# One iteration's order of a decoder layer's attention loop: rotation first, value products in two parts, seven probability slots

## The chip, the cores and the metric

The kernel runs on one core of a Trainium2 chip. The metric is the device time of one execution in microseconds; a program that runs on this core alone has no other core to wait for. Its engines work through one queue each, in the order in which the program issues to them: PE (TensorE, matmuls into PSUM), DVE (VectorE), ACT (ScalarE), POOL (GpSimd) and SP (which issues DMAs). They wait for one another only on semaphores.

## The reference

One decoder layer on x of 2 x 512 x 1024: causal self attention with 32 query heads and 8 key heads of 32 columns and rotary embedding, then a product with a quantised context, then a fixed point linear layer.

```python
q = (x @ Wq).reshape(b, t, N_HEADS, HEAD_DIM).transpose(0, 2, 1, 3)
k = (x @ Wk).reshape(b, t, N_KV, HEAD_DIM).transpose(0, 2, 1, 3)
v = (x @ Wv).reshape(b, t, N_KV, HEAD_DIM).transpose(0, 2, 1, 3)
q = _apply_rope(q, cos, sin)   # concatenate([x1 * c - x2 * s, x1 * s + x2 * c])
k = _apply_rope(k, cos, sin)
scores = einsum('bhqd,bhkd->bhqk', q, repeat(k)) / sqrt(HEAD_DIM)   # causal mask
attn = softmax(scores); ctx = einsum('bhqk,bhkd->bhqd', attn, repeat(v))
x = x + ctx @ Wo
x = x + matmul(fake_quant(layernorm(x)), fake_quant(ctx_4096))
x = x + q8_8_linear(layernorm(x), weight, bias)
```

The result has to be nearly that of f32, so the kernel splits each f32 operand into a high and a low f16 part ("high parts", "low parts") and multiplies the parts.

## The kernel before

A first stage (up to 147 us) normalises and transposes x, splits the weights, projects keys, values and the first tiles of queries and rotates them. The rotated tiles go through DRAM (`rope_scratch`) into the stacks `kstack` and `qstack`. The last stage (from 460 us) holds the rest of the output projection, the context product and the fixed point layer. The change lies in the attention loop between them.

The loop has 16 iterations G, one for each of 2 batches x 8 key heads; an iteration has 4 query heads. Iterations 0 to 7 are called the first half below, 8 is a seam, 9 to 15 are the second half. An iteration does this:

- **The scores, transposed** (`scores_t`, L1224 and L1226): for head j, 8 matmuls into the three PSUM banks `st_ps`. There is one such buffer, so the next one waits for exp (`e_done`). Matmuls run over 1,280 columns of scores and 4 x 128 of mask.
- **exp** (L521, ACT) reads the buffer into `ebuf`, and **p_high** (L527, ACT) writes the f16 high part into a slot. **p_low** writes the low part: on DVE (L800) for head 0 of iterations 0 to 8, on POOL (L1092) for all others. The slots for both parts are a ring over the heads, and p_high waits on `pv_done` until the values of the head that had the slot are done.
- **The maxima for the next iterations**: score units (`scores`, L1205 and L1207, PE) into two alternating banks, each reduced by DVE (L785). A unit's matmuls wait until the unit two places before is reduced (`s_max`). Iteration G works on units 5 to 10 of group G+1 (steps 0 to 5) and 0 to 4 of group G+2 (steps 6 to 10). After step 5 DVE splits the maxima into two f16 parts (`split_max`, L793 and L795), PE transposes them (`max_transpose`, L1214) into bank NUM, ACT copies the row (`max_row`, L515) and SP sends it (`maxima`, L361) into `qstack`, where the next iteration's first scores_t reads it.
- **The values of the iteration before** (`values(G - 1)`, L1243, PE): five products of 16 matmuls, two for the softmax denominators in bank DEN, three for the numerators in bank NUM, with column tiles of 32. DVE then normalises them (`heads_norm`, L805 to L814: transpose, reciprocal, transpose, multiply), ACT makes the high part (`ot_high`, L531), POOL the low part (`ot_low`, L1096).
- **Filler**: in each iteration eight steps of three 128x512 matmuls. Up to iteration 7 they project a further query tile (L1163), later they are the output projection of batch 0 (L1294). Their bank is FILL. The query tile is copied from FILL into `qtile` in SBUF by ACT (`q_copy`, L551), and DVE rotates it from there (`rotate`, L774 to L776), late in the iteration; POOL adds (L1084) and makes the low part (L1088), ACT the high part (L467).
- In the second half ACT turns two context tiles into bytes (`ctx`, L543) and DVE subtracts their zero point (L872); `wo_add` (L819) takes an output chunk out of FILL.

All orders are written out by hand, one list of calls for each engine. `max_transpose(G + 1)` also waits for `o_norm` of heads_norm(G - 1), whose numerators lie in the bank that it writes. The same holds in both programs.

Of the kernel before, what the change touches and what calls it, by code (L numbers as in the profile page):

```python
# [23 lines left out]
F16 = mybir.dt.float16  # L24
# [6 lines left out]
P = 128  # L31
# [10 lines left out]
SLOTS = 6  # L42
# [22 lines left out]
def build(nc, x, ctx_in, wq, wk, wv, wo, s1, z1, s2, z2, ffn_wt, ffn_b, rope_t, ident_t, half_t, out):  # L65
# [10 lines left out]
    with ExitStack() as es:  # L76
# [31 lines left out]
        more = sb("more", [P, 2 * 2 * SCORES], F16)  # L108
# [17 lines left out]
        osum = wkvf[:, 3072:3584]  # L126
        p_slots = [(s1reg, 2560), (s1reg, 3840), (wkvf, 0), (wkvf, 1792)]
        ppair = [region[:, at:at + SCORES].bitcast(F16).rearrange("p (s n) -> p s n", s=2) for region, at in p_slots]
        ppair += [more[:, 2 * SCORES * i:2 * SCORES * i + 2 * SCORES].rearrange("p (s n) -> p s n", s=2) for i in range(2)]

        def ph(head):
            return ppair[head % SLOTS][:, 0, :]

        def pl(head):
            return ppair[head % SLOTS][:, 1, :]

# [5 lines left out]
        qtile = wkvf[:, 1280:1792]  # L142
# [41 lines left out]
        q_out = sem("q_out")  # L184
# [242 lines left out]
        def _(act):  # L427
# [277 lines left out]
        def _(dve):  # L705
# [174 lines left out]
            for G in range(NG):  # L880
                g = G - KV
                maxes(G, 0, 3)
                if g <= 0:
                    p_low(G, 0)
                maxes(G, 3, 4)
                if G:
                    heads_norm(G - 1)
                if g >= 1:
                    wo_add(g - 1, (g - 1) % 2, FILL, 16 * ((g - 1) // 2 + 1))
                maxes(G, 4, 6)  # L890
                if G < NG - 1:
# [8 lines left out]
                if g >= 1:  # L900
                    ctx(g * 2 - 1, 1)
# [660 lines left out]
```

## Time and profile before

| | us |
|---|---|
| median of 3 runs | 613.63 |
| lowest, highest | 611.45, 613.81 |
| the profiled execution | 610.57 |
| its span in the trace | 608.5 |
| busy PE, DVE, ACT, POOL | 493.9, 424.5, 305.7, 259.2 |
| mean granted PE clock | 0.926 |

Busy times are sums over one execution. PE's are modelled ends of pipelined matmuls and overlap. PEclk is the clock that PE was granted as a share of 2.4 GHz; it is 1.00 or 0.50 at each moment (2.4 or 1.2 GHz), and a window shows the mean. A row "[3.98 <-DVE mt L785]" says that the engine stood idle for 3.98 us before the instruction, until that line's instruction ended.

### The profile page before, as it was taken

The page shows a single profiled execution, that of the slowest core. Times are in us where ns is not written, and L with a number is a line of the kernel's source. Part 1 is how long each engine was busy: PE and PEld are TensorE (multiplying, and loading weights), DVE is VectorE, ACT ScalarE, POOL GpSimd, SP SyncE. Part 2 cuts the span into 40 slices and gives each one's busy share as a digit, 9 for nine tenths or more (in the row PEclk, how much of TensorE's full clock was granted, in tenths as well). Part 3 has the DMA queues.
Part 4 walks back from the last instruction along what each step waited for, and adds up shares of the span by engine and source line. Part 5 has one row for each costly group of instructions (what it writes and reads, how often), then busy time and mean ns, then how long its engine had stood idle before and what let it go on. Part 6 is the DMA issues. An engine that isn't in the chain of part 4 may idle for free.

```text
span 608.5 us, 9862 instructions
## 1 busy us (share of the span) xinstructions
PE 493.9 (81%) x3986; PEld 270.9 (45%) x3986; DVE 424.5 (70%) x644; ACT 305.7 (50%) x339; POOL 259.2 (43%) x144
## 2 busy tenths in 40 slices
PE   2788987797797779777869877987789999985777
PEld 2465733243454345434435544544444444444433
DVE  5875366654688887888876778677647776777436
ACT  3653342203575447545737858656682542355533
POOL 4030213332554585457447756555773443140000
PEclk9999989797798898889859989989899999987999
DMA  9923386323100110011004220222227310000015
GB/s 291 274 79 113 99 189 171 104 91 93 34 20 27 45 44 20 27 44 45 18 28 148 89 87 11 79 88 88 74 95 267 121 35 18 0 1 2 2 63 216
DMA packets 42623, 50.82 MB, mean 84 GB/s; under 512 B 4048, under 2 KB 32336, under 8 KB 42576
## 3 DMA queue, kind: packets, MB, share of 16 engines
q1 hardware_dynamic: 25792, 41.69, 20.9%
q10 hardware_dynamic: 16784, 8.46, 5.5%
q8 instruction: 35, 0.57, 0.4%
q14 instruction: 12, 0.10, 0.1%
HBM read 40.57 MB, written 9.44 MB: 82 GB/s over the span
## 4 chain that ended last, share of the span: by engine, by line
PE 54%; DVE 25%; DMA 7%; ACT 6%; issue 4%; POOL 3%; SPq 1%; ACTq 0%; DVEq 0%; POOLq 0%
PE ps L1294 12%; PE ps L1163 8%; PE ps L1243 6%; PE ps L1224 6%; PE ps L1205 5%; DVE s1reg L776 4%; PE ps L1431 4%; PE ps L1388 3%; DMA rope_scratch<-s1reg 3%; DVE mt L785 3%; DVE s1reg L775 3%; DVE s1reg L774 2%; PE ps L1226 2%; DVE stat L729 2%; DVE mh L793 2%
## 5 line engine op out<-in xcount | busy, mean ns | idle before, releaser
L785 DVE TENSOR_REDUCE mt<-ps 128x1 f32<-128x512 f32 (+3 forms) x176 | 108.7, 639 | 56.6 <-PE ps L1207 55.2
L521 ACT ACTIVATE s1reg<-ps 128x1280 f32<-128x1280 f32 x64 | 78.9, 1233 | 98.6 <-PE ps L1226 98.6
L1205 PE MATMUL ps<-kreg,qstack 96*128 96x512 f16 (+3 forms) x256 | 74.2, 329 | 45.3 <-DVE mt L785 40.0
L1163 PE MATMUL ps<-xT,wqx 128*128 128x512 f16 x384 | 103.8, 415 | 3.8 <-DVE s1reg L776 3.8
L1294 PE MATMUL ps<-wo_reg,xT 128*128 128x512 f16 x384 | 96.8, 397 | 0.0
L1092 POOL TENSOR_TENSOR s1reg<-s1reg 128x1280 f16<-128x1280 f32 x19 | 51.3, 2709 | 40.0 <-ACT s1reg L527 40.0
L1092 POOL TENSOR_TENSOR wkv<-s1reg,wkv 128x1280 f16<-128x1280 f32 x19 | 50.6, 2668 | 39.2 <-ACT wkv L527 39.2
L1224 PE MATMUL ps<-qstack,kreg 98*128 98x512 f16 (+3 forms) x256 | 62.5, 321 | 5.2 <-ACT s1reg L521 5.2
L1092 POOL TENSOR_TENSOR more<-s1reg,more 128x1280 f16<-128x1280 f32 x17 | 45.4, 2673 | 36.0 <-ACT more L527 36.0
L1163 PEld LDWEIGHTS ps<-xT,wqx 128*128 128x128 f16 x384 | 38.1, 105 | 49.7 <-issue 18.3
L1205 PEld LDWEIGHTS ps<-kreg,qstack 96*128 96x128 f16 x256 | 26.5, 104 | 67.0 <-DVE mt L785 49.3
L1294 PEld LDWEIGHTS ps<-wo_reg,xT 128*128 128x128 f16 x384 | 37.2, 102 | 42.6 <-issue 7.3
L1207 PE MATMUL ps<-halves 128*128 128x128 f16 x256 | 53.2, 233 | 0.0
L1226 PE MATMUL ps<-halves 128*128 128x128 f16 x256 | 49.2, 229 | 0.0
L1073 POOL TENSOR_TENSOR s1reg<-s1reg 128x512 f32<-128x512 f32 x12 | 15.2, 1265 | 69.1 <-DVE s1reg L776 68.6
L467 ACT ACTIVATE s1reg<-s1reg 128x512 f16<-128x512 f32 x20 | 12.4, 622 | 54.4 <-DMA rope_scratch<-s1reg 43.3
L1224 PEld LDWEIGHTS ps<-qstack,kreg 98*128 98x128 f16 x256 | 26.5, 103 | 29.4 <-ACT s1reg L521 8.7
L1431 PE MATMUL ps<-wo_reg,xT 128*128 128x512 f16 x128 | 30.6, 395 | 6.0 <-ACT s1reg L633 3.6
L1075 POOL TENSOR_TENSOR s1reg<-s1reg 128x512 f16<-128x512 f32 x12 | 15.4, 1287 | 41.4 <-ACT s1reg L467 41.4
L1388 PE MATMUL ps<-qstack,xT 128*128 128x512 f16 x128 | 30.6, 395 | 2.7 <-DVE wqx L924 2.7
L1207 PEld LDWEIGHTS ps<-halves 128*128 128x128 f16 x256 | 26.9, 105 | 9.1 <-issue 2.5
L527 ACT ACTIVATE s1reg<-s1reg 128x1280 f16<-128x1280 f32 x22 | 27.9, 1268 | 0.4
(135 smaller groups left out, 963.0 us busy)
## 6 DMA issues: line engine op xcount, KB each, us to landing
s1reg<-in_ctx SPq DMA_DIRECT2D x16, 512.0 KB, 4.3
qstack<-rope_scratch SPq DMA_DIRECT2D x48, 128.0 KB, 2.5
rope_scratch<-s1reg SPq DMA_DIRECT2D x40, 128.0 KB
qstack<-in_x SPq DMA_DIRECT2D x8, 512.0 KB, 5.2
s1reg<-in_L_attn_Wq ACTq DMA_DIRECT2D x8, 512.0 KB, 5.1
s1reg<-in_L_attn_Wo ACTq DMA_DIRECT2D x8, 512.0 KB, 6.9
s1reg<-in_x SPq DMA_DIRECT2D x16, 256.0 KB, 2.8
out<-s1reg SPq DMA_DIRECT2D x7, 512.0 KB, 2.7
```

The costliest lines, as they stand in the source:

```text
L521: nc.scalar.activation(ebuf[:, j % 2, :], st_ps[:, 0:SCORES], ACT.Exp, scale=EXP_SCALE, bias=P_LOG_SCALE).then_inc(e_done, 1)
L785: nc.vector.reduce_max(mt[:, heads[0]:heads[-1] + 1, qt:qt + 1], ps[:, 3 + n % 2, 0:w * len(heads)].rearrange("p (h n) -> p h n", n=w), AX ...
L1092: nc.gpsimd.tensor_tensor(pl(HG * G + j), ebuf[:, j % 2, :], ph(HG * G + j), ALU.subtract).then_inc(pl_done[j], 1)
L1163: last = mm(out_ap, w(ws, k), xT[:, xs, KT * b + k, :], start=(k == 0 and n == 0), stop=(k == KT - 1 and n == 2))
L1205: mm(ps[:, 3 + n % 2, w * i:w * i + w], qstack[0:QK_ROWS, one(G % KV * HG + h), P * qt:P * qt + P], kstack[0:QK_ROWS, one(G), 0:w], start= ...
L1207: last = mm(ps[:, 3 + n % 2, w * i + P * qt:w * i + w], ident_m, mask_s, start=False, stop=True)
L1224: mm(st_ps[:, SEG[k]:SEG[k] + n], kstack[0:ST_ROWS, one(G), P * k:P * k + P], qstack[0:ST_ROWS, one(slot + j), P * k:T], start=True, stop= ...
L1226: last = mm(st_ps[:, SEG[k]:SEG[k] + P], ident_m, mask_st, start=False, stop=True)
L1243: last = mm(ps[DH * j:DH * j + DH, bank, P * k:T], weight(k), part(HG * G + j)[:, SEG[k]:SEG[k] + n], start=(first and k == 0), stop=(fina ...
L1294: last = mm(ps[:, bank, :], xT[:, os, KT * b + k, t], wo_sb[:, ws, 4 * h:4 * h + 4, k, :], start=(k == 0 and n == 0), stop=(k == KT - 1 an ...
L1388: last = mm(ctx_acc(t)[:, h, :], xT[:, 0, KT * b + k, at], q2[:, KT * b + k, 512 * h:512 * h + 512], start=(k == 0), stop=(k == KT - 1))
L1431: last = mm(ffn_acc(t)[:, h, :], xT[:, xs, KT * b + k, at], ffT[:, ws, k, 512 * h:512 * h + 512], **kw)
```

## The change

- The query tile is rotated by DVE directly from bank FILL (`rotate(G + 11, ps[:, FILL, :])`), as DVE's first step of an iteration; `q_copy`, `qtile` and the semaphore `q_out` go. The 18 matmuls of a query tile ahead of the loop and the two filler steps behind it go too: iteration G now does all eight steps of one tile or chunk.
- `values` is called twice, for the denominators and then for the numerators. The second call stands behind `scores_t` 3 and score unit 5 on PE.
- On DVE `split_max` comes ahead of `heads_norm`, `wo_add` goes to the start of the iteration and the odd context tile to the next one. On ACT `max_row` and `ot_high` come behind the fourth high part.
- The ring has seven slots instead of six. `osum` moves into `dsum`, and heads_norm waits for `ot_lo` ahead of its first step.
- The words "more low parts on GpSimd" have no statement of the program behind them: `if g <= 0: p_low(G, 0)` on DVE and `if G > KV: p_low(G, 0)` on POOL are the same in both.

DVE in one iteration of the first half; `s1reg<-...,rope` are the rotation's steps, `mt<-ps` the maxima of the score units, `mh` the split, `dsum` heads_norm. Before:

```order
L785 TENSOR_REDUCE mt<-ps 128x1 x6
L800 TENSOR_TENSOR wkv<-s1reg,wkv 128x1280
L785 TENSOR_REDUCE mt<-ps 128x2
L805 STREAM_TRANSPOSE dsum<-ps 128x512
L807 RECIPROCAL dcol<-dsum 128x16
L809 STREAM_TRANSPOSE dsum<-dcol 128x512
L814 TENSOR_TENSOR wkv<-ps,dsum 128x512
L785 TENSOR_REDUCE mt<-ps 128x2
L785 TENSOR_REDUCE mt<-ps 128x4
L793 TENSOR_SCALAR mh<-mt 128x16
L795 SCALAR_TENSOR_TENSOR mh<-mt,mh 128x16
L785 TENSOR_REDUCE mt<-ps 128x1 x2
```

The same engine and iteration now, from the rotation on:

```order
L766 TENSOR_TENSOR s1reg<-ps,rope 128x512
L767 TENSOR_TENSOR s1reg<-ps,rope 64x512
L768 TENSOR_TENSOR s1reg<-ps,rope 64x512
L777 TENSOR_REDUCE mt<-ps 128x1 x2
L792 TENSOR_TENSOR s1reg<-s1reg 128x1280
L777 TENSOR_REDUCE mt<-ps 128x1
L777 TENSOR_REDUCE mt<-ps 128x2 x2
L777 TENSOR_REDUCE mt<-ps 128x4
L785 TENSOR_SCALAR mh<-mt 128x16
L787 SCALAR_TENSOR_TENSOR mh<-mt,mh 128x16
L798 STREAM_TRANSPOSE dsum<-ps 128x512
L800 RECIPROCAL dcol<-dsum 128x16
```

The rotation, which stood two maxima behind the split and read `wkv`, stands first and reads PSUM; the split stands ahead of heads_norm instead of behind it.

PE around max_transpose (`mh`) in iteration 1; `kreg,qstack 128x512` is a score unit, `xT,wqx` a filler step, `qstack,kreg` scores_t. Before:

```order
L1226 MATMUL ps<-halves 128x128
L1205 MATMUL ps<-kreg,qstack 128x512
L1207 MATMUL ps<-halves 128x128
L1163 MATMUL ps<-xT,wqx 128x512 x3
L1214 MATMUL ps<-halves,mh 32x128
L1205 MATMUL ps<-kreg,qstack 128x512
L1207 MATMUL ps<-halves 128x128
L1163 MATMUL ps<-xT,wqx 128x512 x3
L1205 MATMUL ps<-kreg,qstack 128x512
L1207 MATMUL ps<-halves 128x128
L1163 MATMUL ps<-xT,wqx 128x512 x9
```

And now:

```order
L1233 MATMUL ps<-wkv,vext 32x128 x2
L1195 MATMUL ps<-kreg,qstack 128x512
L1197 MATMUL ps<-halves 128x128
L1153 MATMUL ps<-xT,wqx 128x512 x3
L1195 MATMUL ps<-kreg,qstack 128x512
L1197 MATMUL ps<-halves 128x128
L1153 MATMUL ps<-xT,wqx 128x512 x3
L1204 MATMUL ps<-halves,mh 32x128
L1153 MATMUL ps<-xT,wqx 128x512 x3
L1195 MATMUL ps<-kreg,qstack 128x512
L1197 MATMUL ps<-halves 128x128
```

The numerators (`vext`) come behind scores_t 3 and unit 5, two units and two filler steps stand between them and max_transpose, and one unit and one filler step fewer stand behind it.

The diff:

```diff
-SLOTS = 6
+SLOTS = 7
...
-        osum = wkvf[:, 3072:3584]
-        p_slots = [(s1reg, 2560), (s1reg, 3840), (wkvf, 0), (wkvf, 1792)]
+        osum = dsum[:, :, :].rearrange("p c r -> p (c r)")
+        p_slots = [(s1reg, 2560), (s1reg, 3840), (wkvf, 0), (wkvf, 1280)]
...
+        p_high_slots = [pair[:, 0, :] for pair in ppair] + [wkvf[:, 2560:2560 + SCORES // 2].bitcast(F16)]
+        p_low_slots = [pair[:, 1, :] for pair in ppair] + [more[:, 4 * SCORES:5 * SCORES]]
...
@@ ACT
-            def q_copy(G):
-
-                act.wait_ge(proj_done, G + 13)
-                if not (isinstance(G, int) and G == 0):
-                    act.wait_ge(rope_mul, G + 12)
-                nc.scalar.activation(qtile, ps[:, FILL, :], ACT.Copy).then_inc(q_out, 1)
...
                 exp(G, 2)
-                if g < 0:
-                    q_copy(G)
                 p_high(G, 2)
+                exp(G, 3)
+                p_high(G, 3)
+                if G < NG - 1:
+                    max_row(G + 1)
                 if G:
                     ot_high(G - 1)
-                exp(G, 3)
-                if G < NG - 1:
-                    max_row(G + 1)
-                p_high(G, 3)
@@ DVE
             def heads_norm(G):
                 dve.wait_ge(den_done, G + 1)
...
+                if G:
+                    dve.wait_ge(ot_lo, G)
...
             for G in range(NG):
                 g = G - KV
-                maxes(G, 0, 3)
+                if 1 <= G <= KV:
+                    rotate(G + 11, ps[:, FILL, :])
+                if g >= 1:
+                    wo_add(g - 1, (g - 1) % 2, FILL, 16 * ((g - 1) // 2 + 1))
+                maxes(G, 0, 2)
                 if g <= 0:
                     p_low(G, 0)
-                maxes(G, 3, 4)
+                if g >= 2:
+                    ctx(g * 2 - 3, 1)
+                maxes(G, 2, 6)
+                if G < NG - 1:
+                    split_max(G + 1)
                 if G:
                     heads_norm(G - 1)
-                if g >= 1:
-                    wo_add(g - 1, (g - 1) % 2, FILL, 16 * ((g - 1) // 2 + 1))
-                maxes(G, 4, 6)
-                if G < NG - 1:
-                    split_max(G + 1)
                 maxes(G, 6, 8)
-                if g < 0:
-                    rotate(G + 12, qtile, (q_out, G + 1))
@@ PE
+            def filler(G, k):
+
+                if G < KV:
+                    if k == 0:
+                        pe.wait_ge(rope_mul, G + 12 if G else 11)
+                    last = q_project(G, (k,))
+                    if k == KT - 1:
                         last.then_inc(proj_done, 1)
...
-            pe.wait_ge(rope_mul, 11)
-            q_project(0, range(0, 6))
             for G in range(NG):
+                slot = G % KV * HG
+                scores_t(G, slot, 0)
+                score_units(G, 0, 2)
+                scores_t(G, slot, 1)
                 filler(G, 0)
+                score_units(G, 2, 4)
+                filler(G, 1)
+                scores_t(G, slot, 2)
+                score_units(G, 4, 5)
                 if G:
+                    values(G - 1, False)
+                scores_t(G, slot, 3)
                 score_units(G, 5, 6)
+                if G:
+                    values(G - 1, True)
                 score_units(G, 6, 7)
                 filler(G, 2)
+                score_units(G, 7, 8)
+                filler(G, 3)
                 if G < NG - 1:
                     max_transpose(G + 1)
+                filler(G, 4)
                 score_units(G, 8, 9)
+                filler(G, 5)
                 score_units(G, 9, 10)
+                filler(G, 6)
                 filler(G, 7)
                 score_units(G, 10, 11)
-            filler(NG, 0)
-            filler(NG, 1)
-            values(NG - 1)
+            values(NG - 1, False)
+            values(NG - 1, True)
```

## Rows read from the trace of the kernel before

**Rows 1.** Windows, one iteration each: stretch, length, busy time by engine (instructions), PEclk, DMA.

```profile
147.52:167.19 19.67, 15.16 (x91) 8.45 (x89) 12.06 (x16) 11.91 (x12) 9.88 (x5) 0.83 0.18 54
...
227.25:247.75 20.50, 16.52 (x171) 9.37 (x170) 17.05 (x22) 11.37 (x12) 12.19 (x7) 0.92 0.12 34
...
309.42:327.16 17.74, 16.99 (x166) 9.61 (x165) 11.13 (x19) 11.00 (x11) 8.92 (x6) 0.79 0.06 18
...
327.16:343.00 15.84, 15.00 (x171) 8.77 (x170) 11.45 (x20) 12.62 (x12) 11.50 (x6) 1.00 0.48 150
...
343.00:363.67 20.67, 16.75 (x171) 9.29 (x170) 15.45 (x21) 12.86 (x12) 13.74 (x6) 0.92 0.29 98
...
383.56:403.46 19.90, 16.81 (x171) 9.21 (x170) 14.39 (x21) 12.74 (x12) 11.62 (x5) 0.91 0.19 64
...
403.46:421.67 18.21, 15.12 (x171) 8.75 (x170) 14.39 (x21) 12.75 (x12) 11.61 (x5) 1.00 0.14 46
...
440.52:460.79 20.27, 15.96 (x224) 8.89 (x223) 9.87 (x12) 12.62 (x12) 11.50 (x5) 1.00 0.25 91
```

**Rows 2.** Timeline, end of iteration 4: start, length, instruction, [idle <-releaser].

```profile
240.40 1.77 DVE L774 TENSOR_TENSOR s1reg<-wkv,rope 128x512 f32<-128x512 f32 x1
...
243.74 3.00 DVE L776 TENSOR_TENSOR s1reg<-wkv,rope 64x512 f32<-64x512 f32 x1
...
247.52 0.34 PE L1205 MATMUL ps<-kreg,qstack 96*128 96x384 f16 x1 [3.98 <-DVE mt L785]
```

**Rows 3.** One line by form: count, ns min/median/max, first, last start.

```profile
L776 DVE TENSOR_TENSOR s1reg<-ps,rope x12: 683/683/685, 33.4 to 137.9; 64x512 f32<-64x512 f32 x12
```

**Rows 4.** Timeline of iteration 11: ACT, DVE, POOL, then PE at max_transpose.

```profile
364.65 1.24 ACT L521 ACTIVATE s1reg<-ps 128x1280 f32<-128x1280 f32 x1 [4.26 <-PE ps L1226]
...
365.92 1.27 ACT L527 ACTIVATE wkv<-s1reg 128x1280 f16<-128x1280 f32 x1
...
367.10 1.22 ACT L521 ACTIVATE s1reg<-ps 128x1280 f32<-128x1280 f32 x1
...
368.50 0.72 DVE L805 STREAM_TRANSPOSE dsum<-ps 128x512 f32<-128x512 f32 x1 [0.52 <-PE ps L1243]
...
370.34 0.69 DVE L814 TENSOR_TENSOR wkv<-ps,dsum 128x512 f32<-128x512 f32 x1
...
373.91 2.35 DVE L793 TENSOR_SCALAR mh<-mt 128x16 f16<-128x16 f32 x1
...
373.62 2.61 POOL L1092 TENSOR_TENSOR more<-s1reg,more 128x1280 f16<-128x1280 f32 x1 [1.14 <-ACT more L527]
...
377.42 0.23 PE L1214 MATMUL ps<-halves,mh 128*32 128x128 f16 x1 [2.92 <-DVE mh L795]
```

**Rows 5.** Timeline of DVE in iteration 9: the same scaling.

```profile
337.39 0.17 DVE L793 TENSOR_SCALAR mh<-mt 128x16 f16<-128x16 f32 x1
```

**Rows 6.** Timeline of PE in iteration 13: max_transpose.

```profile
417.21 0.23 PE L1214 MATMUL ps<-halves,mh 128*32 128x128 f16 x1 [2.91 <-DVE mh L795]
```

**Rows 7.** Chain of waits: start, length, what; values, and three filler steps.

```profile
170.76 2.83 PE ps L1243 x80
...
340.07 1.94 PE ps L1294 x9
```

**Rows 8.** Groups by form, attention loop: busy us, mean ns | idle.

```profile
L785 DVE TENSOR_REDUCE mt<-ps 128x1 f32<-128x512 f32 x56 | 37.8, 689 | 18.2 <-PE ps L1207 17.4
...
L1088 POOL TENSOR_TENSOR s1reg<-s1reg 128x512 f16<-128x512 f32 x8 | 9.2, 1152 | 0.0
...
L800 DVE TENSOR_TENSOR more<-s1reg,more 128x1280 f16<-128x1280 f32 x3 | 4.5, 1484 | 0.5 <-ACT more L527 0.5
```

**Rows 9.** Timeline of SP, iteration 9; chain of waits, iteration 8.

```profile
339.80 0.64 SPq L361 DMA_DIRECT2D qstack<-mrow  x1
...
321.30 4.60 DMA rope_scratch<-s1reg
```

**Rows 10.** Timeline of PE, iteration 0: the second scores_t.

```profile
151.14 0.39 PE L1224 MATMUL ps<-qstack,kreg 98*128 98x512 f16 x1 [1.35 <-ACT s1reg L521]
```

More of the change, by code:

```diff
@@ L803, in heads_norm @@
                 dve.wait_ge(den_done, G + 1)
-                flat_sum = dsum[:, :, :].rearrange("p c r -> p (c r)")
-                nc.vector.transpose(flat_sum, ps[:, DEN, :]).then_inc(den_rows, 1)
+                if G:
+                    dve.wait_ge(ot_lo, G)
+                nc.vector.transpose(osum, ps[:, DEN, :]).then_inc(den_rows, 1)
                 dve.wait_ge(den_rows, G + 1)
@@ L808, in heads_norm @@
                 dve.wait_ge(den_inv, G + 1)
-                nc.vector.transpose(flat_sum, dcol[:, :].unsqueeze(2).broadcast_to([P, T // DH, DH])).then_inc(den_cols, 1)
+                nc.vector.transpose(osum, dcol[:, :].unsqueeze(2).broadcast_to([P, T // DH, DH])).then_inc(den_cols, 1)
                 dve.wait_ge(pv_done, G + 1)
                 dve.wait_ge(den_cols, G + 1)
-                if G:
-                    dve.wait_ge(ot_lo, G)
-                nc.vector.tensor_tensor(osum, ps[:, NUM, :], flat_sum, ALU.mult).then_inc(o_norm, 1)
+                nc.vector.tensor_tensor(osum, ps[:, NUM, :], osum, ALU.mult).then_inc(o_norm, 1)
             def wo_add(c, slot, bank, visit):
@@ L1227, in scores_t, with values @@
                 last.then_inc(st_done, 1)
-            def values(G):
+            def values(G, outputs):
                 for j in range(HG):
@@ L1296, in output @@
                 return last
-            def filler(G, part):
-                c = G if part >= 2 else G - 1
-                k = (part - 2) % 8
-                if c < KV - 1:
-                    if part == 2:
-                        pe.wait_ge(q_out, c + 1)
-                    last = q_project(c + 1, (k,))
-                    if part == 1:
-                        last.then_inc(proj_done, 1)
-                elif c >= KV:
-                    chunk = c - KV
-                    if part == 2:
-                        if chunk:
-                            pe.wait_ge(wo_added, chunk)
+            def filler(G, k):
[4 more added lines that the diff above has]
+                    if k == KT - 1:
+                        last.then_inc(proj_done, 1)
+                else:
+                    c = G - KV
+                    if k == 0:
+                        if c:
+                            pe.wait_ge(wo_added, c)
@@ L1313, in filler @@
                         else:
-                            pe.wait_ge(q_out, KV)
+                            pe.wait_ge(rope_mul, NG + 4)
                             pe.wait_ge(ot_lo, KV - 1)
-                    if part == 1 and chunk == 0:
+                    if c == 0 and k == KT - 1:
                         pe.wait_ge(ot_lo, KV)
-                    last = output(FILL, 0, slice(P * (chunk // 2), P * (chunk // 2) + P), chunk % 2, (k,))
-                    if part == 1:
+                    last = output(FILL, 0, slice(P * (c // 2), P * (c // 2) + P), c % 2, (k,))
@@ L1331, in _ @@
+                filler(G, 1)
+                scores_t(G, slot, 2)
+                score_units(G, 4, 5)
                 if G:
-                    values(G - 1)
-                scores_t(G, G % KV * HG, 2)
-                score_units(G, 4, 5)
-                filler(G, 1)
+                    values(G - 1, False)
+                scores_t(G, slot, 3)
                 score_units(G, 5, 6)
-                scores_t(G, G % KV * HG, 3)
+                if G:
+                    values(G - 1, True)
@@ L1338, in _ @@
                 score_units(G, 6, 7)
                 filler(G, 2)
+                score_units(G, 7, 8)
+                filler(G, 3)
                 if G < NG - 1:
                     max_transpose(G + 1)
-                score_units(G, 7, 8)
-                filler(G, 3)
+                filler(G, 4)
                 score_units(G, 8, 9)
-                for part in range(4, 7):
-                    filler(G, part)
+                filler(G, 5)
                 score_units(G, 9, 10)
+                filler(G, 6)
```

23 lines of the change are left out of this document (9 added, 14 removed).

## The prediction, made before the changed kernel was run

> **What bounds the kernel now.** I read the windows by stage first, then the timeline of one iteration of each kind, then the groups by line. The sixteen iterations of the attention loop, from 147.52 to 460.79, take 313.3 us of the 608.5. They are not alike [rows 1]: 20.5 us in the first half (iterations 2 to 6 each), 17.74 in iteration 8, only 15.84 in iteration 9, 20.67 in 10, 19.9 in 12 (and in 11), 18.21 in 13. The PE instructions are the same 171 in each of these, so the difference is waiting and clock.
>
> First half: DVE starts the rotation at 240.40 and ends it at 246.74, and PE then stands for 3.98 us until DVE has reduced a score unit [rows 2]. The three rotation steps read the SBUF copy of the tile and stand behind GpSimd's low parts; the slowest takes 3.00 us. The twelve rotations ahead of the loop read the tile from PSUM and take 0.68 each [rows 3], the other two steps alike, so 2.1 in all instead of 6.3.
>
> Second half: L793, a 128x16 scaling that starts the split of the maxima, takes 2.35 us in the iterations that repeat, ending 0.03 after the GpSimd low part that began before it [rows 4]. Undisturbed L793 takes 0.17 [rows 5], and that was iteration 9, the 15.84 one. PE waits 2.92 us at max_transpose for the split [rows 4].
>
> The clock is the third piece. Iterations 11 to 13 have the same order, the same wait (2.92 and 2.91 us, [rows 4, 6]) and the same number of matmuls, but 12 shows 0.91 and takes 19.90, 13 shows 1.00 and takes 18.21 [rows 1]. A fall to 1.2 GHz costs 1.7 us. Each of iterations 10 to 13 has such a wait, and three of the four show 0.91 or 0.92; behind the waits of 4 us of the first half the clock always fell (0.92 in iterations 2 to 6).
>
> **The change.** Let t be 0 at the first matmul of scores_t(G,0), all at 2.4 GHz.
>
> PE's lengths: nine filler matmuls take 1.94 [rows 7], so a filler step 0.65, and by columns scores_t (1,792) 0.79 with its start, a score unit 0.23 to 0.5; a values call 2.83 [rows 7], of which the denominators (two of five products) 1.1, the numerators 1.7. PE then has some 14.7 us of work in an iteration.
>
> *Front of the iteration.* exp starts 0.98 after scores_t, lasts 1.24, the high part follows 1.27 after its start, the next exp 1.18 after that [rows 4]. So exp 0 is 0.98 to 2.22, exp 1 starts at 3.43, its high part ends at 5.97. ScalarE then does the rotation's high part (some 0.5) or in the second half a context byte conversion (1.15), and exp 2 ends at E = 7.6 (first half) or 8.25 (second). The rotation, now DVE's first step, runs from 0.8 to 2.9; PE's step behind it waits for the second scores_t until 2.27 anyway and needs the bank only at 3.06. So the rotation lies hidden: DVE comes down by 4.2 us and ScalarE by the 0.6 of the copy. PE idles 1.0 us ahead of the second scores_t, since the filler step no longer stands ahead of it, and 0.4 behind DVE's low part 0 (1.48, [rows 8], ends at 5.75).
>
> *Middle.* scores_t 3 starts at E + 0.05 (first half 7.80, behind the denominators). Unit 5 comes behind it, ends at 9.1, and DVE's maximum over it (0.69, [rows 8]) runs 9.26 to 9.95. Only then can the split start, at 10.0. GpSimd has low part 1 from 6.05 to 8.67 (2.61, [rows 4]), rotated_low 1.15 [rows 8], low part 2 from 9.76 to 12.4. So L793 meets a running low part in every iteration, where in the first half before it ran free. The margin is wide: both follow from E, low part 2 covers E + 2.2 to E + 4.8. L793 ends at 12.4, L795 at 12.6. Behind the split now stand heads_norm's four steps, first to last 1.84 apart, the last 0.69 [rows 4]; GpSimd stands still there, since ot_low waits for a copy that comes later. o_norm comes at 15.15, and max_transpose waits for it, since both use bank NUM. PE has finished its third filler step at 12.7 and waits 2.5 us.
>
> *End.* From max_transpose to the next scores_t it was 4.46 us at full clock (417.21 [rows 6] to 421.67, the end of iteration 13 [rows 1]); one filler step and one unit stand ahead of it now, so 3.55. The iteration takes 15.2 + 3.55 = 18.75. With a fall: 20.45.
>
> *Second half.* The same steps from E = 8.25: unit 5's maximum ends at 10.45, low part 2 runs 9.6 to 12.25, L795 ends 12.5, o_norm 15.0. PE finished at 13.2 and waits 1.9. The context subtraction behind the maxima of units 6 and 7 meets ot_low and holds up the last unit by some 0.4: 15.05 + 3.6 + 0.4 = 19.05 (a fall hides the 0.4: 20.35). The check of this working: by it the order of before, with max_transpose at 13.75 (363.67, where iteration 11 starts [rows 1], to 377.42 [rows 4]), gives 13.75 + 4.46 = 18.21, the very time of iteration 13.
>
> *Ends of the loop.* The 18 matmuls of q_project ahead of it go, but exp 0 waits for rope_high(11), a DMA away, and comes only 0.9 earlier; iteration 0 loses the rotation, and its split meets low part 2 as well. I get the start of iteration 1 at 164.4 instead of 167.19: -2.8. Iteration 14: -0.2. Iteration 15: GpSimd's last low part comes 0.5 later, since ot_high moved behind the third high part: +0.5. The two filler steps that stood behind the loop lay in a wait: 0.
>
> *At nothing:* the seventh slot frees high part 2 from waiting for the numerators, which come later now (11.15 against 7.6); without it 3.5 us. wo_add at the start costs DVE 0.69 in slack. The move of osum into dsum makes the next heads_norm wait for ot_low, done an iteration before. "More low parts on GpSimd" changes nothing: no statement of the two programs differs in it. SP's order is the same; the row of maxima is sent at 15.75, 3.0 us before its reader, where before it had 3.2 at least (339.80 to 343.00, [rows 9, 1]); I take it as hidden, bounds 0 and +1.6 per full-clock iteration (4.6 us, a scratch write sixteen times as large, [rows 9]).
>
> *The clock* is the unknown. The waits of 2.5 and 1.9 us lie between those of iteration 9, all under 1 us, which kept 1.00, and those of 2.9 (three falls of four). Bounds: no fall, or one in each iteration. By nearness I take 7 falls in iterations 1 to 8, 3 in 9 to 13, half a one in 14.
>
> The row shows a fall after 2.91 us. The Trainium skill (TensorE: Matmul & The Clock Gate, "HAM oscillation") ties the fall to waits longer than any that I expect here; by that rule the new kernel would keep 2.4 GHz throughout, which is rival B. The rows speak against it, since waits as short as 2.9 did it.
>
> *Sum* against the profiled execution, 610.6 us (3.1 below the median of the runs, 613.6): iterations 1 to 8 take 7 x 20.45 + 18.75 = 161.9 instead of 160.0, +1.9. Iterations 9 to 13 take 3 x 20.35 + 2 x 19.05 = 99.2 instead of 94.5, +4.7 (iteration 9 alone loses 3 to 4). With -2.8, -0.2 and +0.5: +4.1. So 614.7 for a profile, 617.6 for the median.
>
> **Rivals.**
> A, the forecast: the rotation's 4 us are given back at the split, and the clock keeps falling. +1 to +9 (a fall every time). 613 to 623.
> B, the clock stays up in most iterations because the waits are shorter than before: 8 x 18.75 = 150.0 (-10), 5 x 19.05 (+0.8), ends -4: -13 at most, 607 as its middle, 600.5 at its end. For it: 2.5 and 1.9 are below 2.9, one of four such waits cost nothing. Against it: iteration 0 shows 0.83 with waits of 1.35 us [rows 10] and less, so short waits close together do it too. This is the rival on the faster side; it decides from about four falls fewer than I take.
> C, the split does not meet low part 2 (GpSimd later or DVE earlier than I have it): o_norm at 12.9, 16.5 us in the first half, 17.2 in the second: -43, 571. For it: iteration 9's 15.84. Against it: the margin above.
> D, the row of maxima comes late at its reader: full-clock iterations become 20.35, total +9, 623. For it: 0.2 us less than the least slack before. Against: 8 KB only.
>
> **Chances.** A 0.50, B 0.27, C 0.08, D 0.10, something else 0.05. A measurement of this kernel can tell about 0.5%, 3.1 us, from no change. A gives slower 0.40 and same 0.10; B faster 0.20 and same 0.07; C faster; D slower; the rest a little of each. The time is A's, 617.6. A's own range is 613 to 623; for eight in ten I go from 603 to 624, which leaves out C and B's end.
>
> **What would show it.** Right: the rotation's third step at 0.7 us reading ps, no PE wait of 4 us there; the split's scaling (L785 of the new program) at 1.5 to 2.6 us in nearly every iteration, in the first half too, with a GpSimd low part ending as it ends; a PE wait at max_transpose of 2 to 2.6 us, released by heads_norm's last multiply; iterations of 18.7 or 20.4. Wrong: the split at 0.17 us and iterations near 16.5 (C); PEclk at 1.00 through the loop (B); PE waiting at scores_t for a DMA (D).

## The result, and the profile after

The changed kernel takes 617.73 us (median, 616.37 to 618.72) against 612.77 for the kernel before on the same chips (610.13 to 615.84), 12 runs each: ratio 1.0079, 95% interval 1.0059 to 1.01, so 5.0 us slower, a small loss that is clear of the noise. The forecast was 617.6. The execution that was profiled took 617.0 us, with a span of 615.2 and a mean granted clock of 0.94. That is 6.4 us above the profiled execution of before.

Windows of the changed kernel, one iteration each (the first is iteration 0 from its first exp; then 4, 8, 9, 11, 14, 15), to be held against [rows 1]:

```profile
150.15:170.43 20.28, 14.71 (x77) 7.43 (x78) 11.11 (x11) 10.18 (x9) 7.79 (x3) 0.77 0.14 41
...
231.63:252.04 20.41, 16.96 (x171) 9.19 (x170) 15.27 (x21) 11.00 (x11) 11.32 (x6) 0.92 0.11 35
...
313.59:334.03 20.44, 16.97 (x171) 9.21 (x170) 15.29 (x21) 11.00 (x11) 11.31 (x6) 0.92 0.18 53
334.03:352.61 18.58, 15.18 (x172) 8.74 (x170) 11.93 (x19) 12.74 (x12) 10.24 (x5) 1.00 0.24 81
...
371.19:389.76 18.57, 15.18 (x171) 8.73 (x170) 12.59 (x20) 12.74 (x12) 11.99 (x6) 1.00 0.20 74
...
426.91:446.39 19.48, 15.54 (x161) 8.40 (x160) 10.19 (x16) 12.74 (x12) 12.90 (x6) 0.91 0.25 85
446.39:467.43 21.04, 14.95 (x217) 8.35 (x216) 10.94 (x13) 12.59 (x12) 11.95 (x6) 1.00 0.29 97
```

The first half still takes 20.4 us with a clock of 0.92, although DVE is busy 1.8 us less in an iteration. Iteration 8, once 17.74, now takes 20.44, and iteration 9, once 15.84, takes 18.58. Only iterations 10 to 12 gained by more than 0.4 us: they take 18.57 or 18.58 each, at full clock, where before they took 20.67, 19.89 and 19.90; iteration 13, which had kept its clock before, went from 18.21 to 18.57. Iteration 0 lost most: from its first matmul (143.70) it takes 26.73 in place of 19.67, though it starts 3.8 us earlier.

Timeline of iteration 4 (first matmul at 231.63), which answers to [rows 2]; DVE, POOL and PE:

```profile
233.71 0.68 DVE L768 TENSOR_TENSOR s1reg<-ps,rope 64x512 f32<-64x512 f32 x1
...
241.36 2.63 POOL L1082 TENSOR_TENSOR more<-s1reg,more 128x1280 f16<-128x1280 f32 x1
...
241.51 2.51 DVE L785 TENSOR_SCALAR mh<-mt 128x16 f16<-128x16 f32 x1
...
244.06 0.17 DVE L787 SCALAR_TENSOR_TENSOR mh<-mt,mh 128x16 f16<-128x16 f32 x1
...
246.00 0.69 DVE L805 TENSOR_TENSOR dsum<-ps,dsum 128x512 f32<-128x512 f32 x1
...
246.84 0.22 PE L1204 MATMUL ps<-halves,mh 128*32 128x128 f16 x1 [2.39 <-DVE dsum L805]
247.38 0.66 SPq L362 DMA_DIRECT2D qstack<-mrow  x1
```

The rotation's last step takes 0.68, reading the bank, and is over 2.8 us into the iteration. The split's first step L785, a 128x16 scaling, starts 0.15 us behind the start of GpSimd's low part 2 (L1082) and ends 0.03 behind its end. Four steps of heads_norm (transpose, reciprocal, transpose, multiply) stand behind it, and PE waits 2.39 us for the last of them. One line by form for the rotation's last step (answering [rows 3]) and for both steps of the split: count, ns min/median/max, first and last start:

```profile
L768 DVE TENSOR_TENSOR s1reg<-ps,rope x20: 683/684/685, 33.3 to 315.7; 64x512 f32<-64x512 f32 x20
```
```profile
L785 DVE TENSOR_SCALAR mh<-mt x16: 174/2144/2536, 132.0 to 437.4; 128x16 f16<-128x16 f32 x16
L787 DVE SCALAR_TENSOR_TENSOR mh<-mt,mh x16: 174/176/2528, 132.2 to 439.2; 128x16 f16<-128x16 f32 x16
```

The median of the 16 scalings is 2.1 us, against the 0.17 of [rows 5]. The same place in iteration 11 (first matmul at 371.19), answering to [rows 4]:

```profile
380.77 2.62 POOL L1082 TENSOR_TENSOR more<-s1reg,more 128x1280 f16<-128x1280 f32 x1 [0.79 <-ACT more L528]
...
381.63 1.79 DVE L785 TENSOR_SCALAR mh<-mt 128x16 f16<-128x16 f32 x1
...
386.24 0.22 PE L1204 MATMUL ps<-halves,mh 128*32 128x128 f16 x1 [1.67 <-DVE dsum L805]
...
386.78 0.61 SPq L362 DMA_DIRECT2D qstack<-mrow  x1
```

Here the split starts 0.86 into the low part, so it pays less, and PE waits 1.67 in place of 2.92. The clock then stays up. Windows from max_transpose to the next iteration, of iteration 4 and of iteration 11:

```profile
246.84:252.04 5.20, 5.20 (x19) 2.15 (x20) 2.43 (x4) 0.79 (x2) 3.72 (x2) 0.67 0.25 80
...
386.24:389.76 3.52, 3.52 (x19) 1.71 (x20) 2.90 (x5) 1.92 (x3) 2.41 (x2) 1.00 0.31 98
```

The same 19 matmuls take 5.20 us behind a wait of 2.39 and 3.52 behind a wait of 1.67: 1.7 us, granted 0.67 and 1.00.

Iteration 0, timeline of POOL, DVE and PE:

```profile
159.95 5.18 POOL L1082 TENSOR_TENSOR wkv<-s1reg,wkv 128x1280 f16<-128x1280 f32 x2 [1.57 <-ACT wkv L528]
...
160.81 1.78 DVE L785 TENSOR_SCALAR mh<-mt 128x16 f16<-128x16 f32 x1
...
162.63 2.53 DVE L787 SCALAR_TENSOR_TENSOR mh<-mt,mh 128x16 f16<-128x16 f32 x1
...
165.21 0.23 PE L1204 MATMUL ps<-halves,mh 128*32 128x128 f16 x1 [3.28 <-DVE mh L787]
```

Low parts 2 and 3 follow each other without a gap (5.18 for two), and both steps of the split are held, one by each. PE waits 3.28 us.

### The profile page after: what moved, and what is told of

It reads as the page before. It is cut to its first block, busy times and chain, and to the rows that moved or that the text cites. A ratio compares the mean times of both kernels' runs of the same rounds, so it can differ in the third digit from the quotient of the medians.

```text
span 615.2 us, 9909 instructions
## 1 busy us (share of the span) xinstructions
PE 491.4 (80%) x3986; PEld 267.2 (43%) x3986; DVE 405.8 (66%) x644; ACT 302.8 (49%) x331; POOL 254.4 (41%) x144
## 4 chain that ended last, share of the span: by engine, by line
PE 40%; DVE 30%; DMA 11%; ACT 9%; issue 7%; POOL 2%; SPq 1%; ACTq 0%; DVEq 0%; POOLq 0%
PE ps L1286 10%; PE ps L1153 7%; DVE mh L785 5%; DMA rope_scratch<-s1reg 5%; ACT s1reg L522 5%; PE ps L1421 4%; DVE mt L777 4%; DMA qstack<-rope_scratch 3%; PE ps L1378 3%; PE ps L1195 3%; PE ps L1214 3%; PE ps L1233 2%; DVE stat L721 2%; DVE dsum L802 2%; DVE dsum L798 2%
## 5 line engine op out<-in xcount | busy, mean ns | idle before, releaser
L1153 PE MATMUL ps<-xT,wqx 128*128 128x512 f16 x384 | 110.9, 431 | 3.8 <-DVE s1reg L768 3.8
L1214 PE MATMUL ps<-qstack,kreg 98*128 98x512 f16 (+3 forms) x256 | 58.6, 306 | 29.0 <-ACT s1reg L522 26.6
L1195 PE MATMUL ps<-kreg,qstack 96*128 96x512 f16 (+3 forms) x256 | 68.8, 315 | 12.2 <-DVE mt L777 6.3
L1197 PE MATMUL ps<-halves 128*128 128x128 f16 x256 | 50.5, 225 | 0.0
L1082 POOL TENSOR_TENSOR s1reg<-s1reg 128x1280 f16<-128x1280 f32 x16 | 41.8, 2617 | 16.8 <-ACT s1reg L528 16.8
L1216 PE MATMUL ps<-halves 128*128 128x128 f16 x256 | 47.3, 222 | 0.0
L1086 POOL TENSOR_TENSOR xT<-dsum,xT 128x512 f16<-128x512 f32 x16 | 20.8, 1297 | 61.5 <-ACT xT L532 61.5
L1082 POOL TENSOR_TENSOR wkv<-s1reg,wkv 128x1280 f16<-128x1280 f32 x16 | 41.8, 2616 | 10.5 <-ACT wkv L528 10.5
L1082 POOL TENSOR_TENSOR more<-s1reg,more 128x1280 f16<-128x1280 f32 x15 | 39.2, 2618 | 12.2 <-ACT more L528 12.2
L1063 POOL TENSOR_TENSOR s1reg<-s1reg 128x512 f32<-128x512 f32 x12 | 15.2, 1267 | 69.1 <-DVE s1reg L768 68.6
L528 ACT ACTIVATE wkv<-s1reg 128x1280 f16<-128x1280 f32 x27 | 34.3, 1270 | 6.2 <-PE ps L1233 5.6
L1065 POOL TENSOR_TENSOR s1reg<-s1reg 128x512 f16<-128x512 f32 x12 | 15.5, 1289 | 42.7 <-ACT s1reg L468 42.7
L785 DVE TENSOR_SCALAR mh<-mt 128x16 f16<-128x16 f32 x16 | 32.7, 2046 | 0.5
```

Source lines behind the costliest of these rows:

```text
L528: nc.scalar.activation(ph(HG * G + j), ebuf[:, j % 2, :], ACT.Copy).then_inc(ph_done, 1)
L785: nc.vector.tensor_scalar(mh[:, 0, :], m, 1.0 / M_UNIT, None, ALU.mult).then_inc(m_hi, 1)
L1082: nc.gpsimd.tensor_tensor(pl(HG * G + j), ebuf[:, j % 2, :], ph(HG * G + j), ALU.subtract).then_inc(pl_done[j], 1)
L1153: last = mm(out_ap, w(ws, k), xT[:, xs, KT * b + k, :], start=(k == 0 and n == 0), stop=(k == KT - 1 and n == 2))
L1195: mm(ps[:, 3 + n % 2, w * i:w * i + w], qstack[0:QK_ROWS, one(G % KV * HG + h), P * qt:P * qt + P], kstack[0:QK_ROWS, one(G), 0:w], start= ...
L1197: last = mm(ps[:, 3 + n % 2, w * i + P * qt:w * i + w], ident_m, mask_s, start=False, stop=True)
```

## The experiments

The theory after the result: the 4 us that the rotation frees come back because the split of the maxima meets low part 2 on GpSimd, and what stands behind the split (heads_norm, then max_transpose) carries the delay to PE; 2.4 us a time and 1.7 for the clock. The rivals: it is heads_norm's length ahead of max_transpose alone, it is the clock alone, or it is the longer chain through seven slots. Four kernels (normalisation ahead of the split, low part 2 behind the split, the clock alone, six slots) ran beside one set of runs of before (median 612.41), the other four beside another (614.97). Behind each measured time stand its ratio to the kernel before of the same set and the 95% interval.

**Normalisation ahead of the split.** In the changed kernel:

```
-                if G < NG - 1:
-                    split_max(G + 1)
                 if G:
                     heads_norm(G - 1)
+                if G < NG - 1:
+                    split_max(G + 1)
```

> The new kernel with one pair of calls exchanged on DVE: heads_norm ahead of split_max. Theory 1 (the loss sits at max_transpose: the split stands behind GpSimd's low part 2 and heads_norm stands behind the split): heads_norm's steps now run while low part 2 runs, the split meets an idle GpSimd at 0.17 us, max_transpose starts at 13.0 instead of 14.8 to 15.05 after the iteration's start. Iterations 1 to 8 come from 20.4 to 16.5 us, 9 to 13 from 18.6 to 17.1, with PEclk at 1.00 through nearly all of them; iteration 0 keeps its blocked split. The whole: 577 us, some 41 less than the new kernel. Theory 2 (the loss sits in PE's new order at the front, 0.9 us at the second scores_t and 0.2 behind DVE's low part): the exchange changes nothing of that, within 5 us of 617.7.

Measured: 574.91 us, 0.9379 (0.9313 to 0.9445). Its timeline in iteration 4 (first matmul at 218.22):

```profile
227.96 2.62 POOL L1082 TENSOR_TENSOR more<-s1reg,more 128x1280 f16<-128x1280 f32 x1
227.98 0.71 DVE L798 STREAM_TRANSPOSE dsum<-ps 128x512 f32<-128x512 f32 x1
228.72 0.25 DVE L800 RECIPROCAL dcol<-dsum 128x16 f32<-128x16 f32 x1
229.01 0.71 DVE L802 STREAM_TRANSPOSE dsum<-dcol 128x512 f32<-128x512 f32 x1
...
229.83 0.69 DVE L805 TENSOR_TENSOR dsum<-ps,dsum 128x512 f32<-128x512 f32 x1
230.44 0.17 DVE L785 TENSOR_SCALAR mh<-mt 128x16 f16<-128x16 f32 x1
...
230.96 0.09 PEld L1204 LDWEIGHTS ps<-halves,mh 128*32 128x32 f16 x1 [0.42 <-DVE mh L787]
```

The four steps of the normalisation take the same 0.71, 0.25, 0.71 and 0.69 with the low part beside them as without it; only the split is sensitive, and it starts so late (0.14 us ahead of the low part's end at 230.58) that it still takes 0.17. PE's weight load for max_transpose waits 0.42 us and its matmul not at all, iterations 1 to 8 take 16.28 us and the clock is 1.00. So heads_norm's length alone is harmless: the order of the two is worth 43 us. Iteration 0 has no heads_norm, and kept its 3.28.

**Low part 2 behind the split, order untouched.** One wait on GpSimd in the changed kernel:

```
+                if G < NG - 1:
+                    pool.wait_ge(m_ready, G + 2)
                 p_low(G, 2)
```

> The new kernel with one wait added on GpSimd: low part 2 starts only when the split is done (m_ready). The order of DVE stays. Theory 1 (GpSimd's running low part is what holds the split): both split steps at 0.17 to 0.3 us in every iteration, iteration 0 too, max_transpose at 13.0, iterations 1 to 8 at 16.5 us, 9 to 13 at 17.0, iteration 0 some 4 us shorter; the whole 572 us, though GpSimd does the same work later. Theory 2 (DVE's order or its sum of work sets the time, the long split only fills idle time): no gain, or a loss of up to 1.3 us per iteration by the later low part, 617 to 635 us.

Measured: 570.57 us, 0.9302 (0.9265 to 0.9338). In iteration 4 (first matmul at 214.94):

```profile
224.81 0.17 DVE L785 TENSOR_SCALAR mh<-mt 128x16 f16<-128x16 f32 x1
...
225.28 2.62 POOL L1082 TENSOR_TENSOR more<-s1reg,more 128x1280 f16<-128x1280 f32 x1 [0.57 <-DVE mh L787]
```

GpSimd waits 0.57 us, the split costs 0.17 in all 16 places, and iterations 1 to 8 take 16.39 (16.73 in two). Low part 2 starts 0.6 us later in the iteration than in the changed kernel, and no more was needed. This is the cleanest test: no instruction of DVE or PE is moved, and 47 us go. It settles that the meeting, and not the work behind it, is the cause.

**The same wait in the kernel before.** Same edit, ahead of its p_low(G, 2).

> The kernel before with low part 2 on GpSimd behind the split (the wait of low_part_waits, nothing else). First half unchanged at 20.5 us or up to 0.5 longer, since its split ran free already (it comes at 11.0 us, low part 2 at 11.7). Second half: the split at 0.17 us, max_transpose at 10.7 instead of 13.75, iterations 10 to 13 from 19.7 on the mean to 16 us, no fall there: 597 us, 16 less. If the collision in the second half of before were harmless: 613 us.

Measured: 598.82 us, 0.9736 (0.9686 to 0.9786). The first half stays at 20.57, since its rotation still stands behind the low parts; iterations 10 to 13 take 16.48 in place of 18.2 to 20.7. Windows, iterations 4 and 12:

```profile
230.43:250.98 20.55, 16.51 (x171) 9.46 (x170) 17.02 (x22) 11.36 (x12) 12.18 (x7) 0.92 0.12 34
...
378.49:394.97 16.48, 15.04 (x171) 8.79 (x170) 13.81 (x21) 12.73 (x12) 11.99 (x6) 1.00 0.26 84
```

Four kernels now form a square. With low part 2 free to meet the split, the change costs 0.8% of the time of before. With low part 2 held back, it takes it from 0.9736 to 0.9302, 27 us less. The change is good; what it is worth depends on one meeting elsewhere. (The two pairs of ratios come from different sets of runs; the 27 us are far above what these differ by.)

**The direct rotation alone, in the kernel before.** The rotation moves ahead of the sixth unit's maximum and reads the bank; the copy to SBUF goes:

```
-                maxes(G, 4, 6)
+                maxes(G, 4, 5)
+                if g < 0:
+                    rotate(G + 12, ps[:, FILL, :])
+                maxes(G, 5, 6)
```

> The kernel before with the direct rotation alone: q_copy and qtile go, DVE rotates from bank FILL between the maxima of units 4 and 5, PE's next query tile waits for it. Orders, slots, values and split stay as before. If the rotation's 4.2 us are real where DVE is the engine waited for: the PE wait of 3.98 us and the fall behind it go, the split stays ahead of low part 2's neighbours as before, iterations 1 to 7 come from 20.5 to about 16.5 us (0.8 us of the rotation stays on PE's path at filler step 2), the second half stays: 583 us. If DVE's long rotation only filled time that the loop needs anyway (the new kernel's 20.4 us would be the floor of the chain through exp): no change, 613 us.

Measured: 602.64 us, 0.9813 (0.9759 to 0.9867): 12 us gained, well short of what I expected. Timeline of iteration 4 (first matmul at 224.84):

```profile
234.79 2.61 POOL L1083 TENSOR_TENSOR s1reg<-s1reg 128x1280 f16<-128x1280 f32 x1 [0.19 <-ACT s1reg L526]
...
236.28 1.14 DVE L783 TENSOR_SCALAR mh<-mt 128x16 f16<-128x16 f32 x1
237.35 1.15 POOL L1087 TENSOR_TENSOR xT<-wkv,xT 128x512 f16<-128x512 f32 x1
...
237.46 1.08 DVE L785 SCALAR_TENSOR_TENSOR mh<-mt,mh 128x16 f16<-128x16 f32 x1
...
238.59 0.23 PE L1205 MATMUL ps<-halves,mh 128*32 128x128 f16 x1 [2.19 <-DVE mh L785]
```

The expectation had missed two shifts: the split comes 0.5 us later than in the kernel before (+11.44 of the iteration against +10.97), as the rotation stands ahead of it, and low part 2 comes 1.8 earlier (+9.95 against +11.75). So L783 meets the low part and L785 the ot_low behind it. It fails in the way the changed kernel does: what was won at the rotation is paid back at the split. The wait of 2.19 is followed by a fall of the clock in most iterations, not in this one; two neighbouring windows:

```profile
204.94:224.84 19.90, 16.81 (x172) 9.17 (x171) 14.74 (x22) 11.00 (x11) 11.29 (x6) 0.91 0.11 34
224.84:243.05 18.21, 15.12 (x171) 8.74 (x170) 14.73 (x22) 11.01 (x11) 10.14 (x6) 1.00 0.13 39
```

**The clock alone.** Sixteen extra matmuls of 256 columns, into columns that nothing reads, ahead of each max_transpose of the changed kernel; they wait for the iteration's fourth exp, since the columns lie in the scores_t buffer:

```
+                    idle_work(G, 16)
                     max_transpose(G + 1)
```

> The new kernel with 16 dead matmuls of 256 columns (1.7 us at 2.4 GHz) into unused columns of a score bank ahead of each max_transpose, where PE waits 2.4 us in the first half and 1.7 in the second. All else stays. If the fall of the clock behind the wait costs 1.7 us in iterations 1 to 8 (and some in 0 and 14): PEclk 1.00 in these, 18.7 us instead of 20.4, 9 to 13 unchanged at 18.6 to 18.8; the whole 602 us, 15 less for more work. If the clock is not on the path there: 617 us or some more.

Measured: 603.45 us, 0.9836 (0.9795 to 0.9877). Timeline of iteration 3, and its window:

```profile
221.72 1.91 PE L1203 MATMUL ps<-halves 128*128 128x256 f16 x16
...
224.27 0.22 PE L1209 MATMUL ps<-halves,mh 128*32 128x128 f16 x1 [0.64 <-DVE dsum L805]
```
```profile
209.08:227.79 18.71, 17.02 (x187) 10.29 (x186) 15.25 (x21) 11.00 (x11) 11.30 (x7) 1.00 0.13 37
```

More work for PE, and 14 us less: each of iterations 1 to 8 loses the 1.7 us of its fall, 13.6 in all, and keeps the place of its max_transpose, with the extra matmuls in the wait (18.72 in place of 20.40). Iterations 0 and 14 gained 2.2 and 1.7 more in this execution, and the loop began 3.4 us later (147.06 against 143.70). So of the 4.1 us per iteration between the changed kernel and the one with the order turned, 1.7 are clock and 2.4 are the wait, and with the wait filled the clock does not fall.

**The coupling through the bank.** The transposed maxima go to bank DEN, and max_transpose waits for heads_norm's first step in place of its last (for G = 1, where there is none, for a rotation):

```
-            return ps[:, NUM, :].bitcast(F16)[0:2 * HG * TT, 0:P]
+            return ps[:, DEN if G else NUM, :].bitcast(F16)[0:2 * HG * TT, 0:P]
...
-                    pe.wait_ge(o_norm, G - 1)
+                    pe.wait_ge(den_rows, G - 1)
```

> The new kernel with the transposed maxima in bank DEN (free after heads_norm's first transpose) instead of NUM, from iteration 0's max_transpose(1) on. The split still stands behind low part 2. It takes the coupling to o_norm away alone: max_transpose 1.8 us earlier, at 13.0 (first half) and 13.2 (second). Iterations 1 to 8: 16.9 us, no fall, since PE's wait there shrinks to 0.6; 9 to 13: 17.0; the whole 581 us. If the block of the split alone made the wait: less than 5 us of gain.

Measured: 602.41 us, 0.9808 (0.9746 to 0.9871): 15 us less than the changed kernel, well short of what was expected. Waits of PE, iteration 3 (first matmul at 206.53):

```profile
219.90 0.22 PE L1206 MATMUL ps<-halves,mh 128*32 128x128 f16 x1 [0.56 <-DVE dsum L798]
...
222.24 0.39 PE L1195 MATMUL ps<-kreg,qstack 96*128 96x512 f16 x1 [1.37 <-DVE mt L777]
```

The wait of 2.39 became two, since the maxima of units 6 and 7 stand behind heads_norm as well and PE needs their banks 2 us later. Iterations took 18.43 without a fall and 20.1 to 20.45 with one (three of eight). A second consumer of the same late engine stood right behind the first. Without a fall the coupling to o_norm was therefore worth only 0.3 us an iteration (18.43 against the 18.72 with the extra matmuls); most of the 15 us are falls that did not come.

**Six slots.** SLOTS back to 6 in the changed kernel, to test the prediction's remark that the seventh saves 3.5 us:

> The new kernel with SLOTS = 6 again. The prediction said that without the seventh slot high part 2 would wait for the numerators, 3.5 us in an iteration. Theory A (that wait adds to the iteration): 20.4 becomes 22 to 24 us, the whole 640 us or more. Theory B (the wait moves low part 2 behind the split, so that the split runs free, and the wait costs less than that gives): high part 2 starts at 11.3, the split takes 0.17 us, max_transpose at 13.0, and the row of maxima, sent behind the fourth high part, sets the next start: iterations 1 to 8 at 17.5 us, 9 to 13 at 18.0; the whole 590 us.

Measured: 586.43 us, 0.9564 (0.9527 to 0.9601). Timeline of iteration 3 (first matmul at 203.65):

```profile
213.50 0.17 DVE L785 TENSOR_SCALAR mh<-mt 128x16 f16<-128x16 f32 x1
...
214.59 1.27 ACT L528 ACTIVATE wkv<-s1reg 128x1280 f16<-128x1280 f32 x1 [3.33 <-PE ps L1233]
...
215.94 2.62 POOL L1082 TENSOR_TENSOR wkv<-s1reg,wkv 128x1280 f16<-128x1280 f32 x1 [2.51 <-ACT wkv L528]
...
218.47 0.66 SPq L362 DMA_DIRECT2D qstack<-mrow  x1
...
220.50 0.39 PE L1214 MATMUL ps<-qstack,kreg 98*128 98x512 f16 x1 [0.33 <-DMA qstack<-mrow]
```

The wait of 3.33 us for the slot is there as foreseen, but it delays low part 2 past the split, and the iteration is 16.85 long, 3.5 us shorter than with seven slots. The seventh slot makes ScalarE early enough for the meeting. What six slots cost against the two versions without the meeting is some 0.5 us in most iterations (16.85 against 16.28 and 16.39 in the first half, 17.34 against 16.84 and 16.97 in iterations 11 and 13), part of it PE's wait for the row of maxima (2.0 us from issue to reader). The whole is 12 to 16 us longer than these two versions (586.43 against 574.91 and 570.57); I did not follow the rest, of which 3 to 5 us lie behind the start of iteration 15.

**The version to keep.** Normalisation ahead of the split; in iteration 0 low part 2 waits for the split, and three filler steps come ahead of the second scores_t:

```
                 if G:
                     heads_norm(G - 1)
+                if G < NG - 1:
+                    split_max(G + 1)
...
+                if G == 0:
+                    pool.wait_ge(m_ready, 2)
                 p_low(G, 2)
...
+                early = 3 if G == 0 else 0
+                for k in range(early):
+                    filler(G, k)
                 scores_t(G, slot, 1)
```

> norm_first with iteration 0 mended, to see whether a still faster version follows: low part 2 of iteration 0 waits for the split (GpSimd's low parts 2 and 3 stand back to back there and hold both split steps, 1.8 and 2.5 us), and three filler steps run ahead of the second scores_t, where PE waits 5 us for the first exp. Iteration 0 comes from 26.3 to about 20 us, the rest unchanged at 16.3 and 16.8: 569 us. If the block in iteration 0 lies beside the fall of the clock: 573 us.

Measured: 569.95 us, 0.9267 (0.9221 to 0.9312), 7.3% below the kernel before. It is the lowest median that I ran, but not told apart from low part 2 held back in every iteration (0.9302, 0.9265 to 0.9338). Windows of iterations 0, 4 and 12:

```profile
143.01:163.50 20.49, 18.08 (x90) 9.20 (x90) 7.99 (x13) 12.09 (x11) 8.42 (x4) 0.68 0.22 64
212.34:228.62 16.28, 15.23 (x172) 8.73 (x171) 12.94 (x21) 10.99 (x11) 11.33 (x7) 1.00 0.15 43
345.65:362.50 16.85, 15.12 (x172) 8.73 (x171) 10.97 (x20) 12.74 (x12) 12.11 (x6) 1.00 0.23 80
```

Iteration 0 takes 5.8 us less than with the order turned alone (26.28). PE is now busy 15.2 of 16.28 us in the first half.

## Why the prediction was right, point by point

**The rotation hides: right.** 0.68 a step, over at +2.8 of the iteration, no PE wait at a score unit above 0.17 us; PE's wait ahead of the second scores_t is 0.88 (1.0 in the prediction).

**The split meets low part 2 in every iteration: right.** In iteration 4 low part 2 started at +9.73 (9.76 predicted), the split at +9.88 (10.0), o_norm came at about +15.1 (15.15) and max_transpose ran at +15.21, after 2.39 us of waiting (2.5). In iteration 11 it ran at +15.05 (15.05) after 1.67 (1.9). That this meeting is the cause, and not only beside it, is shown by the wait on GpSimd, which alone took 47 us away. What was judged a wide margin, though, was 0.15 us on the one side (the start of the low part) and 2.5 on the other: low part 2 started 0.6 us later with the wait on GpSimd, and that was enough for rival C. In iterations 9 to 13 the split came 0.86 behind the low part's start.

**The clock: right in kind, wrong in count.** Predicted were 7 falls in iterations 1 to 8 and 3 in 9 to 13; there were 8 and none, and one in iteration 14, behind a wait of 2.22. Iterations 9 to 13 so took 92.9 us (5 x 18.58) where 99.2 were predicted: -6.3, of which 3 x 1.77 for the falls that did not come. Iterations 1 to 8 took 163.6 against 161.9, the eighth fall. The Trainium skill (TensorE: Matmul & The Clock Gate, "HAM oscillation") would have had no fall at all, as rival B; waits of 2.2 to 2.7 us were followed by one in nine of nine iterations of the changed kernel (1 to 8, and 14), so the measurement decides against it.

**The 0.4 us of the context subtraction: not paid by DVE.** It started 0.15 us ahead of ot_low (387.20 and 387.35), and GpSimd paid: its step took 1.61 in place of 1.16, off the path. Hence 18.58 and not 19.05; for the two iterations that were taken without a fall that is the other 0.9 us.

**Iteration 0: the term that was mis-sized.** The prediction let iteration 1 start at 164.4; it started at 170.43, 6.0 later. Of that, 1.2 are ahead of exp 0: it came at 150.15, not 0.9 earlier than before but 0.3 later, since the last tile of the rotations ahead of the loop, whose transfer to the scratch was issued at 142.19, reached its reader only at 148.2. (Why that transfer was slow I did not test; in the kernels built from the changed one exp 0 came at 148.6 to 152.5.) The other 4.8 are the split and what follows it. "Its split meets low part 2 as well" was right, but the working took from the middle iterations that ot_low's wait keeps GpSimd still behind low part 2. Iteration 0 has no ot_low, so low part 3 followed at once, the second step of the split paid 2.53 as well, and the clock fell (1.7). The run with low part 2 held back sizes it: there the stretch from exp 0 to iteration 1 took 16.0 us (149.42 to 165.43) in place of 20.3, with neither the held split nor the fall. So the meeting in iteration 0 cost 4.3, and the forecast, with 15.5 for the stretch, had in effect left nothing for it; the last 0.5 stay unassigned. The kernel to keep shows the price from the other side: without this meeting and with fillers earlier, 5.8 us less.

**The sum** came out by two errors of opposite sign: +6.0 for iteration 0, -6.3 for iterations 9 to 13, and +1.7 for 1 to 8, with +0.8 and +0.3 in iterations 14 and 15. That makes +2.5, as the spans show (6.7 us above that of before, where 4.1 were forecast). The median came out at the forecast only because this profiled execution lies 0.7 below its median, where that of before lay 3.1 below. (613.6 + 4.1 is 617.7; the prediction writes 617.6.) Against the 12 runs of before, whose median is 612.77 and not 613.63, the change cost 5.0 us where 4.1 were forecast. The total is better than its parts, and that is luck.

**"Without it 3.5 us" (the seventh slot): wrong.** The wait exists (3.33), but the iteration without the seventh slot is 3.5 us shorter, not longer. A wait was priced by itself, with the rest of the iteration held still, in the very place where the rest depended on it.

**A reading that was off.** The prediction counts 171 PE instructions in iteration 8 of before too; its row shows 166, with a clock of 0.79 [rows 1]. Nothing in the sum rests on it.

**Rival D, the row of maxima: did not decide.** It was sent at +15.75 as worked out; with 2.98 us to its reader in iteration 11 (386.78 to 389.76) no wait showed. With six slots 2.0 us were 0.3 short.

## What to carry to other kernels

When a step is freed on an engine, ask which instructions come to run beside each other that did not before, and look for the smallest of them: a 128x16 scaling of 0.17 us cost 2.5 and, with what stood behind it and the clock, 4.1 us an iteration. Put instructions that are not held up (here transposes, a reciprocal, operations that read a PSUM bank) beside the other engine's long operation and the sensitive ones behind it, or let the engine with slack wait for the one without. A price for an edit worked out with everything else held still can have even its sign wrong where a meeting of two engines lies near, as the seventh slot shows.

## What the runs showed of the hardware

The split's scaling, when it comes up while a GpSimd operation runs, ends 0.03 us after it: it took 2.51, 1.79 and 1.14 us where 2.48, 1.76 and 1.12 of the low part were left. The two engines here wait for one another with no semaphore between them. The Trainium skill (SBUF — State Buffer, "Who interferes with whom") says that the two engines share a port pair as an exclusive lock for certain DVE operations, those with two SBUF inputs among them; the traces agree: L787 (two SBUF inputs) was held for 2.53, and L805 (one input in PSUM), the reciprocal and both transposes kept their 0.69, 0.25 and 0.71 beside a running low part. Even so small an operation as the 128x16 scaling, with one input, paid the whole rest of the GpSimd operation. And of two GpSimd operations without a gap, each held one step of the split: the DVE step in between did not make the second GpSimd operation late (5.18 us for the two).

PE doing useless work made the kernel 14 us faster (603.45 against 617.73). Waits of PE at max_transpose and what followed: 0.63 to 0.99 with the extra matmuls, no fall in iterations 1 to 8; 0.55 to 0.90 with another of 1.37 behind it, a fall in three of eight; 1.67, none in five; 2.17 to 2.20 (the direct rotation alone), a fall in five of six; 2.22 to 2.73, a fall each time; 2.92, three of four before [rows 1, 4, 6]; 3.28 in iteration 0, a fall in three kernels (the changed one, the order turned, the other bank) and none with six slots, where the clock was 1.00 in the 3.54 us behind it. In iteration 0 of before the clock was 1.00 up to 152 and 0.50 from 153 to 159: it fell during a wait of 1.13 us that ended at 153.56, with one of 1.35 us two microseconds earlier [rows 10]. A wait of one length can go either way; that part stays open.
